# Keys before queries in the first projections of an attention and adapter layer

### What does this kernel compute?

```python
q = rope((x @ w_q.T).reshape(b, s, H, HD))            # 16 batches, s = 512, E = 256, H = 16, HD = 16
k = rope((x @ w_k.T).reshape(b, s, H, HD))
v = (x @ w_v.T).reshape(b, s, H, HD)
att = softmax(einsum('bqhd,bkhd->bhqk', q, k) / sqrt(HD))
y = einsum('bhqk,bkhd->bqhd', att, v).reshape(b, s, E) @ w_o.T
x = layernorm(x + y)
base = x @ W_base + b_base
h = relu(einsum('btd,ndh->nbth', x, W_enc) + b_enc)   # 8 adapters, width 64
losses = mean((einsum('nbth,nhd->nbtd', h, W_dec) + b_dec - x) ** 2)
adp = connected_idx[argmin(losses, axis=0)]           # one adapter for each batch
x = layernorm(x + base + relu(x @ W_down[adp] + b_down[adp]) @ W_up[adp] + b_up[adp])
```

### What does the change do?

The prologue takes the keys of projection 1 ahead of the queries of projection 0: the load of the weights (the key weights before x, the query weights behind it), their split on DVE, the matmuls, the rotation on DVE, the splits on ACT, and the copies into the stacks on both queues. The copies of query rows on POOL's queue now come behind those of key rows. VectorE rotates projection 2 behind the splits of both others, except for its first piece.

```diff
-DVE_ROPE, POOL_ROPE = (0, 1, 2), (3, 4, 5, 6, 7, 8, 9)
-ROWS, POOL_ROWS = range(len(KPARTS)), {0: (0, 2, 4), 1: (3, 5)}
-QK_AT = (-4, -3, -2, -1, 3, 6, 22, 34, 42, 53)
+DVE_ROPE, POOL_ROPE = (1, 0, 2), (3, 4, 5, 6, 7, 8, 9)
+ROWS, POOL_ROWS = range(len(KPARTS)), {1: (3, 5), 0: (0, 2, 4)}
+QK_AT = (-3, -4, -2, -1, 3, 6, 22, 34, 42, 53)
...
-            load_qk(QUERY, 0)
+            load_qk(KEY, 0)
             for c in range(EC):
                 load_x(0, c)
-            load_qk(KEY, 0)
+            load_qk(QUERY, 0)
...
+            high_part(1)
+            middle_part(1)
             high_part(0)
             middle_part(0)
             high_weight(0)
             high_weight(1)
-            high_part(1)
-            middle_part(1)
             high_part(2)
...
-                dve.wait_ge(wqk_st, 2 * k + 1)
+                dve.wait_ge(wqk_st, 2 * (KEY - k) + 1)
...
-            split(0, wq, wq_raw, 0)
+            split(KEY, wk, wk_raw, 0)
             for c in range(EC):
                 dve.wait_ge(xhi_st[0], c + 1)
                 nc.vector.tensor_tensor(xt[:, LO, c, :], xraw[:, c, :], xt[:, HI, c, :].bitcast(F32),
                                         ALU.subtract).then_inc(xlo_st[0], 1)
-            split(1, wk, wk_raw, 0)
+            split(QUERY, wq, wq_raw, 0)
             dve.wait_ge(trig_in, 16 * 2)
             for piece in range(4):
-                turn(0, piece)
-            turn(1, 0)
+                turn(1, piece)
+            turn(0, 0)
+            turn(0, 1)
+            leave(1)
+            turn(0, 2)
+            turn(0, 3)
+            low_part(1)
             leave(0)
-            turn(1, 1)
+            turn(2, 0)
             low_part(0)
-            turn(1, 2)
-            turn(1, 3)
-            for piece in range(3):
+            for piece in range(1, 4):
                 turn(2, piece)
-            leave(1)
-            turn(2, 3)
-            low_part(1)
             leave(2)
...
-                        pe.wait_ge(wqk_st, 2 * which + 2)
+                        pe.wait_ge(wqk_st, 2 * (KEY - which) + 2)
...
-                    if m == 0 and n < 2 * EC:
+                    if m == DVE_ROPE[0] and n < 2 * EC:
                         pe.wait_ge((xhi_st, xlo_st)[n // EC][b], n % EC + 1)
```

### What does the profiler show before the change?

How to read it: one execution, slowest core, us unless ns; L and a number is a source line. 1 busy time by engine, 2 the same in 40 slices (tenths; PEclk the granted TensorE clock), 3 DMA queues, 4 the chain that set the end, 5 groups by cost and what they waited for, 6 DMA issues and landing times.

```text
span 222.2 us, 4252 instructions; the slowest of 8 cores (216.3 to 222.2 us)
## 1 busy us (share of the span) xinstructions
PE 199.2 (90%) x1574; PEld 134.1 (60%) x1574; DVE 144.4 (65%) x327; ACT 121.9 (55%) x261; POOL 62.6 (28%) x76
## 2 busy tenths in 40 slices
PE   7798949999999898998999999899998999999990
PEld 2563743768544344553487755368767656999870
DVE  3587828666687785888873798976483450257345
ACT  2346254346898789685565655857446488303110
POOL 2066625747666673641000000100000110011003
PEclk9999975579999999999999999999999999999996
DMA  4935973020048155059000000000000001000102
GB/s 103 303 95 156 237 158 112 17 55 3 4 120 248 38 142 143 4 152 182 4 0 3 0 3 3 0 4 1 0 3 1 3 0 50 0 0 4 47 0 94
DMA packets 16088, 13.86 MB, mean 62 GB/s; under 512 B 3666, under 2 KB 14867, under 8 KB 16003
## 3 DMA queue, kind: packets, MB, share of 16 engines
q1 hardware_dynamic: 15588, 12.09, 20.3%
q0 software_dynamic: 480, 1.51, 2.5%
HBM read 6.12 MB, written 1.05 MB: 32 GB/s over the span
## 4 chain that ended last, share of the span: by engine, by line
PE 64%; DVE 15%; DMA 7%; ACT 5%; issue 5%; POOL 1%; SPq 1%; DVEq 0%; ACTq 0%
PE work L1058 27%; PE ps_o L1058 13%; PE ps_m L1058 11%; PE ps_s L1058 11%; DVE mx L798 7%; DMA x<-decT 4%; DMA oT<-wkT 3%; ACT pr L569 3%; PE work L1176 1%; DVE x L875 1%; DVE xraw L926 1%; POOL rstd L523 1%; DVE bn L860 1%; ACT turning L562 1%; PE work L1217 1%
## 5 line engine op out<-in xcount | busy, mean ns | idle before, releaser
L798 DVE TENSOR_REDUCE mx<-ps_m 128x1 f32<-128x512 f32 x128 | 85.8, 686 | 38.3 <-PE ps_m L1058 36.9
L569 ACT ACTIVATE pr<-ps_s 128x512 f32<-128x512 f32 x128 | 74.8, 599 | 42.0 <-PE ps_s L1058 40.7
L1058 PE MATMUL ps_m<-ks,qs 96*128 96x512 bf16 x128 | 52.7, 413 | 4.3 <-DVE mx L798 2.5
L1058 PE MATMUL ps_s<-qs,ks 98*128 98x256 bf16 x256 | 49.9, 278 | 3.7 <-ACT pr L569 3.3
L523 POOL TENSOR_TENSOR rstd<-ve,mhalf 128x1 f32<-128x1 f32 x16 | 8.5, 548 | 112.5 <-DVE ve L870 112.5
L1058 PE MATMUL work<-xt,wqkv 128*128 128x512 f32 (+1 forms) x60 | 28.8, 552 | 4.7 <-ACT vs L562 2.9
L1058 PEld LDWEIGHTS ps_s<-qs,ks 98*128 98x128 bf16 x256 | 17.9, 99 | 24.2 <-ACT pr L569 11.7
L1058 PE MATMUL ps_o<-pr,vs 128*17 128x256 f32 x512 | 30.7, 380 | 0.0
L1058 PEld LDWEIGHTS ps_o<-pr,vs 128*17 128x17 f32 x512 | 13.4, 97 | 14.1 <-issue 4.5
L1058 PEld LDWEIGHTS ps_m<-ks,qs 96*128 96x128 bf16 x128 | 12.9, 101 | 14.1 <-DVE mx L798 9.4
L1058 PEld LDWEIGHTS work<-xt,wqkv 128*128 128x128 f32 x60 | 14.2, 254 | 8.3 <-ACT vs L562 3.1
(11 more groups left out here) (134 smaller groups left out, 249.7 us busy)
## 6 DMA issues: line engine op xcount, KB each, us to landing
ks<-parts SPq DMA_DIRECT2D x22, 128.0 KB, 2.4
qs<-parts SPq DMA_DIRECT2D x12, 128.0 KB, 2.3
qs<-parts SPq DMA_DIRECT2D x21, 64.0 KB, 2.0
xraw<-xT SPq DMA_DIRECT2D x4, 256.0 KB, 6.0
x<-x SPq DMA_DIRECT2D x1, 1024.0 KB, 5.7
out<-x SPq DMA_DIRECT2D x4, 256.0 KB, 2.2
turning<-wup SPq DMA_DIRECT2D x1, 520.0 KB
x<-encT POOLq DMA_DIRECT2D x1, 512.0 KB, 7.2
```

The lines of the kernel that those rows point to most:

```text
L569: nc.scalar.activation(pr[:, i % PR_RING, k % 2, 2 * (k // 2):2 * (k // 2) + 2, :], ps_s[:, k % 2, :, :], ACT.Exp, scale=float(HD) ** -0.5 ...
L798: nc.vector.tensor_reduce(mx[:, h // HC, k % 2, h % HC:h % HC + 1], ps_m[:, k % 2, :], AX_X, ALU.max).then_inc(mx_st, 1)
L1058: return nc.tensor.matmul(dst, lhsT, rhs, start=first, stop=last, skip_group_check=True)
```

### How long did it take before?

| | us |
|---|---|
| time before, median of 3 runs | 223.65 (223.43 to 226.54) |
| the profiled execution | 224.05 |
| its span on the slowest core | 222.2 (cores: 216.3 to 222.2) |
| PE busy | 199.2 (90%) |
| DVE busy | 144.4 (65%) |
| ACT busy | 121.9 (55%) |
| POOL busy | 62.6 (28%) |

### What was predicted before the run?

Bounds: first maxima waiting for the stack of keys, then TensorE waiting for ScalarE's copy of values. Maxima 1.3 us and decoder load 1.7 us earlier, some 1.6 us reaching the end: 222.0 us, between 219.5 and 224.2.

### Faster or slower?

Slower: a run takes 0.96% more time than it did.

Over 20 runs each, the changed kernel takes 225.65 us (median) against 223.58 us for the kernel before. The ratio is 1.0096, with a 95% interval of 1.0074 to 1.0118: slower by about 2.1 us, where 1.6 us less had been forecast, and outside the range given. Each ratio in this document leaves out the executions that the chip ran in its slower state, so it can differ a little from the quotient of the medians. The profiled execution took 226.41 us, its slowest core 224.6 us (core 7; the eight cores 217.9 to 224.6).

The account below looks back on a forecast made before the run.

Parts of the forecast that it names:

- VectorE's and GpSimd's schedule: Before the first maxima: keys' low part done about 16.2 us instead of 19.48, queries' about 17.5, decoder load near 18.6.
- The landing of the last query copy: Last copy into the stacks, issued near 18.5 us, lands near 20.9, so first maxima start about 21.0 instead of 22.36.
- crowding: Strongest way to be wrong: earlier weight loads crowd copies into the stacks, the wait and low-clock stretch grow; 226 us.
- The wait for values is shortened by earlier weights: Decoder load 1.7 us earlier, still taking 8.8 us; TensorE's wait ends near 29.1 us, still over 2 us long.
- The gain of 1.6 us from keys first: Everything after TensorE's wait for values is a full TensorE, so some 1.6 us reach the end.
- The low clock: Slow stretch behind the wait for values, 15.5 us at clock 0.59, only moves forward; keeping it high gives up to 4 us.

### Why was the prediction wrong?

**The main cause.** The 1 MB of encoder and decoder weights that GpSimd loads went out 1.7 us earlier on the slowest core (1.5 us as medians of the eight cores), and the encoder's half of it went just ahead of SyncE's last copy of the query rows that the first maxima need (TensorE's first matmuls for the row maxima, at unit 0). This copy, 64 KB issued at 18.21 us, took 7.57 us to land, and the first maxima started at 24.0 to 25.8 us instead of 21.2 to 22.4. With only GpSimd's copies put back in their old order, so that the weights went out 1.06 us later than in the changed kernel, the copies of query rows landed in 2.2 to 2.8 us and the kernel took 222.47 us instead of 225.65 (ratios to the kernel before 0.9971 and 1.0096, with intervals that do not overlap). It was the weights and not the order of GpSimd's copies: with that order as changed, and only the weights held until the query rows had landed, the first maxima started at 19.9 to 22.0 us. In the old kernel the same weights moved ahead alone made the last key copy take 9.16 us and the kernel 228.17 us.

**VectorE's and GpSimd's schedule: right.** The forecast added up the operations and had the keys' low part done at 16.2 us, the queries' at 17.5, the last query copy issued near 18.5 and the decoder load near 18.6. They came at 16.2, 17.4, 18.21 and 18.61.

**The landing of the last query copy: the step that failed.** It was forecast at 20.9 us, 2.4 us after its issue. It landed at 25.78, after 7.57 us. In the old profile the medians of SyncE's copies are 2.4 us for those of keys and 2.0 us for queries of this size, and a few long landings do not show in a median. The old profile had the other price too: the copies of projection 2's queries, issued from 20.1 us just behind the same weights, took 6.7 to 6.9 us. Nothing waited for them there, so they stood in no chain. The forecast named this crowding as its strongest way to be wrong, at 226 us, but left it outside its range, which ended at 224.2 us, and put nothing for it into its sum. What decided it was the order of issue: the encoder's load at 17.88 stood ahead of the query copy at 18.21, while in the old kernel the last key copy, at 19.5, had gone out ahead of that load (19.57) and landed in 2.6 us.

**Contention by queue.** Between 20 and 22 us on the slowest core, as the loads of weights began, SyncE's queue moved 5 packets and GpSimd's 35 (0.14 MB, so 4 KB each). All DMA engines together moved 73 GB/s then and 303 in the next 2 us, so the loads were slow themselves at first; why stays open. The Trainium skill, DMA: Bandwidth & Descriptors, section "Issuing engines are not separate DMA queues", says that DMAs started by ScalarE, SyncE or GpSimd run on the same 16 DMA engines and interleave; the trace agrees that two queues are no shelter, but the interleaving was far from even. Its section "Queues, rings and completion order" has each DMA engine drain a whole packet of some 9 to 17 descriptors from one ring before it turns to the next. By that page and the 4 KB above, if each of these 4 KB is one descriptor, my estimate is that one engine's sixteenth of the encoder's 512 KB, 8 descriptors, fits in one such turn. The landings agree: with the encoder's load ahead and the decoder's behind, the small copy landed 0.3 us after the encoder's; with both ahead a key copy took 9.16 us. No run varied the size of a load, so this stays an argument.

**The wait for values is shortened by earlier weights: right in direction only.** TensorE's wait for ScalarE's copy of values, which stands behind the decoder weights, was forecast to end at 29.1 instead of 30.73 us and still to last over 2 us; the gain of 1.6 us was this difference. The load took 9.0 us where 8.8 had been put, but nothing waited for the copy any more, in any core. TensorE's own matmuls, late by then, held it back: it started at 28.3 to 32.4 us over the cores, against 27.5 to 30.1 before. The other way round, with the weights held until the query rows had landed, the first maxima came at 19.9 to 22.0 us, the wait for values grew to as much as 5.5 us, and the kernel took 224.79 us. What matters is which of two landings comes last: the query and key rows (first maxima) or the decoder's weights (copy of values, and behind it the split of projection 3's keys). Both use the same DMA engines, and in these runs what brought one of them forward delayed the other.

**The gain of 1.6 us from keys first: not shown.** With crowding undone and keys still first, the first maxima began some 0.8 us earlier than in the old kernel (medians 21.2 and 21.9 us), where 1.3 had been forecast. The weights went out only 0.3 us earlier, so the wait for values ended at 29.2 us, as in the old kernel (29.0). The total, 0.9971 with an interval from 0.9936 to 1.0007, leaves a gain of up to 1.4 us or none. No run had both the weights 1.7 us earlier and the copies landing in time.

**The low clock: not what cost the time.** In TensorE's idle time of 5.6 us the granted clock fell on the slowest core, to 0.51 as the mean from 25 to 30 us, so from 2.4 to 1.2 GHz. (The old kernel had such stretches too: on its slowest core the clock was low from about 30 to 44 us and from 47 to 51, not up to 60.) With 20 more matmuls on zeros ahead of the first maxima it stayed at 1.00 on all eight cores in those 5 us, and the kernel took 225.66 us. The faster matmuls brought ScalarE's copy of values forward by 1.0 us (median), but SyncE started its copies of the keys of projection 3 no earlier (32.3 us in both), and TensorE's wait for these keys grew. The added zeros also delayed the first maxima in single cores, so a small gain from the clock may be hidden.

### What carries over to other kernels?

A small copy on a critical path belongs ahead of a large load, even if that load is on another queue: issued 0.07 us ahead of the loads a key copy landed in 2.6 us, and issued 0.33 us behind one of them a query copy took 7.57 us. When a reorder moves two streams of transfers against each other, price each copy by its place behind the loads, and look in the old profile for copies that already stood there, even where nobody waited for them. When two waits follow one another, the later one is slack for the first: removing one is worth what the other leaves, not its own length.

### What did the runs show of the hardware?

As GpSimd's loads began, SyncE's copies nearly stopped: in one window of 2 us the software queue moved 35 packets and the hardware queue 5, and in the kernel before 70 and none. The loads themselves were slow in these windows, with 73 and 143 GB/s on the core's DMA engines, and about 300 in the 2 us behind them. A copy of 64 KB took 2.2 to 2.8 us issued ahead of the loads, 6.0 to 7.7 us over the cores with 512 KB issued just ahead of it and as much just behind, and a copy of 128 KB took 9.16 us behind 1 MB. And a granted clock of 1.00 instead of 0.50 to 0.71 in six cores, for about 5 us of matmuls, changed the time by less than could be measured (225.66 against 225.65 us), since the chain behind them hung on ScalarE, GpSimd, SyncE's order of issue and a DMA.
